# Two output projections in fp16 parts instead of fp32, and block scales moved to GpSimd, in a decoder layer

### What is the reference?

```python
# x, ctx: (128, 128, 256); H = 16 heads of 16; FFN width 704
x = layernorm(x + self_attention(x))          # ... context @ Wo.T + bo
x = layernorm(x + cross_attention(x, ctx))    # ... context @ Wout.T + bout
x = layernorm(x + ffn(x))

def fp4_quant_dequant(x):                     # blocks of 16 along the last axis
    scale = max(|xb|) / 6, at least 1e-12
    return nearest(_GRID, |xb / scale|) * sign(xb) * scale

def ffn(x):
    h = silu(fp4_linear(x, w_gate)) * fp4_linear(x, w_up)
    return fp4_linear(h, w_down)              # both operands through fp4_quant_dequant
```

### What does the change do?

Both output projections are computed from fp16 parts. Their weights are split during self-attention like the others, scaled by 16 (`W_SCALE`); the biases are scaled too, and the residual divides by 16. ScalarE's copy now makes the high part, and VectorE makes the low part from PSUM (`low_normalised`), for the self projection at the end of the step before. In the steps that have a cross context, the scales of h's blocks are computed by GpSimd (`scales_of_h`) and no longer by VectorE, which waits for GpSimd's previous ones before it overwrites the maxima.

```diff
-        wself16 = sb("wself16", [P, 2, 3, KC, D], F16)
-        wcross16 = sb("wcross16", [P, 2, 3, KC, D], F16)
+        wself16 = sb("wself16", [P, 2, 4, KC, D], F16)
+        wcross16 = sb("wcross16", [P, 2, 4, KC, D], F16)
...
-            t.cn = sb("cn_" + n, [P, KC, P])
+            t.cn = sb("cn_" + n, [P, 2, KC, P], F16)
...
             def by_token_biased(to, lhs, w, bias):
 
                 pe.matmul(to[:, 0:D], ones[:, :], bias, start=True, stop=False)
-                for c in range(KC):
-                    ins = pe.matmul(to[:, 0:D], lhs[:, c, :], w[:, c, :], start=False, stop=(c == KC - 1))
+                for n, (x_part, w_part) in enumerate(PARTS):
+                    for c in range(KC):
+                        ins = pe.matmul(to[:, 0:D], lhs[:, x_part, c, :], w[:, w_part, 3, c, :], start=False,
+                                        stop=(n == len(PARTS) - 1 and c == KC - 1))
                 return ins
...
+            pe.wait_ge(s["w_split"], 3 + 4 + 1)
             keys_values("attention")
...
                     pe.wait_ge(s["cn_o"], o + 1)
-                    by_token_biased(bank[1], no.cn, wself[:, 3, :, :], out_bias[:, 0, :]).then_inc(s["wo_o"], 1)
+                    by_token_biased(bank[1], no.cn, wself16, out_bias[:, 0, :]).then_inc(s["wo_o"], 1)
...
                     pe.wait_ge(s["cn_n"], cx + 1)
-                    by_token_biased(bank[2], nb.cn, wcross[:, 3, :, :], out_bias[:, 1, :]).then_inc(s["wo_n"], 1)
+                    by_token_biased(bank[2], nb.cn, wcross16, out_bias[:, 1, :]).then_inc(s["wo_n"], 1)
...
-                if 0 <= i - FIRST_CROSS < 3:
+                if 0 <= i - FIRST_CROSS < 4:
                     act.wait_ge(s["wcross_in"], 16)
                     high_weights(wcross16, wcross, i - FIRST_CROSS, 1)
+                if i - FIRST_CROSS == 4:
+                    high_weights(wself16, wself, 3, 1)
...
-                    act.activation(flat(t.cn[:, :, :]), src[:, 0:D], ACT.Copy).then_inc(s["cn_" + n], 1)
+                    act.activation(flat(t.cn[:, 0, :, :]), src[:, 0:D], ACT.Copy).then_inc(s["cn_high_" + n], 1)
...
+                def scales_of_h(half):
+                    at_least(pool, "hf" + str(half), ga)
+                    pool.tensor_scalar(hs[:, half, 0, :], hs[:, half, 2, :], 2.0 ** (H_BITS - 13) / 6.0,
+                                       TINY * 2 ** H_BITS, ALU.mult, ALU.max).then_inc(s["hscaled" + str(half)], 1)
...
                     pool.wait_ge(s["rnd0"], ga + 1)
-                    taken0 = mark(take_off(0))
+                    take_off(0)
+                    scales_of_h(0)
                     pool.wait_ge(s["rnd1"], ga + 1)
-                    taken1 = mark(take_off(1))
-                    ready(taken1)
+                    take_off(1)
+                    scales_of_h(1)
+                    pool.wait_ge(s["hscaled1"], ga + 1)
                     scale_h(1)
-                    ready(taken0)
+                    pool.wait_ge(s["hscaled0"], ga + 1)
                     scale_h(0)
...
-                if 0 <= part < 3:
+                if 0 <= part < 4:
                     low_weights(wcross16, wcross, part, 1, 4 + part)
+                if part == 4:
+                    low_weights(wself16, wself, 3, 1, 4 + part)
...
+            def low_normalised(t, n, src, tile):
+                dve.wait_ge(s["cn_high_" + n], tile + 1)
+                dve.tensor_tensor(flat(t.cn[:, 1, :, :]), src[:, 0:D], flat(t.cn[:, 0, :, :]), ALU.subtract)\
+                   .then_inc(s["cn_" + n], 1)
...
             low_keys_of_mem(range(2, 9))
+            low_normalised(no, "o", bank[1], 0)
             for r in range(STEPS):
...
-                    summed_o = residual(bank[1], x_o[:, o % 2, :], no)
+                    summed_o = residual(bank[1], x_o[:, o % 2, :], no, 1.0 / W_SCALE)
...
                     stats(no, "o", halves_o)
...
+                if cx is not None:
+                    low_normalised(nb, "n", bank[2], cx)
                 if ga is not None:
                     dve.wait_ge(s["h0"], ga + 1)
+                    at_least(dve, "hscaled0", ga)
                     round_h[0].maxima(hh[:, 0, :])
                     gated1 = times_gate(1)
                 if cx is not None:
                     dve.wait_ge(s["x1"], cx + 1)
                     dve.wait_ge(s["wo_n"], cx + 1)
-                    summed_n = residual(bank[2], x1[:, cx % 3, :], nb)
+                    summed_n = residual(bank[2], x1[:, cx % 3, :], nb, 1.0 / W_SCALE)
...
                 if ga is not None and cx is not None:
-                    at_least(dve, "hf0", ga)
-                    round_h[0].scales()
                     dve.wait_ge(s["h1"], ga + 1)
+                    at_least(dve, "hscaled1", ga)
                     round_h[1].maxima(hh[:, 1, :])
...
-                if ga is not None and cx is not None:
-                    at_least(dve, "hf1", ga)
-                    round_h[1].scales()
...
                 if ga is not None and cx is not None:
                     round_h[0].divide(hh[:, 0, :])
                     round_h[1].exponents()
+                nxt = tile_of(r + 1, NORM1)
+                if nxt is not None:
+                    low_normalised(no, "o", bank[1], nxt)
                 if dn is not None and cx is not None:
                     summed_f = output_sum()
```

More of the change, by code:

```diff
@@ L69 @@
     "mt_ps_a mt_a score_a0 score_a1 exp_a0 exp_a1 pv_a ct_a tok_a ctxn_a ctx_out0 ctx_out1 "
-    "x_in0 x_in1 att_in0 att_in1 cn_ps_o cn_o wo_o stat_o rstd_o shift_o x1 xt_ps_b xt_high_b xt_rest_b xt_b sums_done "
+    "x_in0 x_in1 att_in0 att_in1 cn_ps_o cn_high_o cn_o wo_o stat_o rstd_o shift_o x1 hscaled0 hscaled1 xt_ps_b xt_high_b xt_rest_b xt_b sums_done "
     "mem_in0 mem_in1 mem_in2 mem_in3 mem_high mem_split kv_ps kv_high k_low q_ps_b q_b q_rest_b q_low_b v_b max_ps_b0 max_ps_b1 max_b0 max_b1 mt_ps_b mt_b "
-    "score_b0 score_b1 exp_b0 exp_b1 pv_b ct_b tok_b ctxn_b cn_ps_n cn_n wo_n stat_n rstd_n "
+    "score_b0 score_b1 exp_b0 exp_b1 pv_b ct_b tok_b ctxn_b cn_ps_n cn_high_n cn_n wo_n stat_n rstd_n "
     "x2_norm xq_c xt_ps_c xt_high_c xt_rest_c xt_c gate0 up0 gate1 up1 tanh0 tanh1 h0 h1 rnd0 rnd1 hf0 hf1 "
@@ L1165, in _ @@
                     out_rows = small_sb[:, SMALL["bo"].start:SMALL["bout"].stop]
-                    dve.tensor_copy(flat(out_bias)[high, :], out_rows[high, :])
-                    link(dve.tensor_copy(out_high[low, :], out_rows[low, :]))
-                    dve.tensor_tensor(flat(out_bias)[low, :], out_rows[low, :], out_high[low, :], ALU.subtract)\
+                    dve.tensor_scalar(flat(out_bias)[high, :], out_rows[high, :], W_SCALE, None, ALU.mult)
+                    link(dve.tensor_scalar(out_high[low, :], out_rows[low, :], W_SCALE, None, ALU.mult))
+                    dve.scalar_tensor_tensor(flat(out_bias)[low, :], out_rows[low, :], W_SCALE, out_high[low, :],
+                                             ALU.mult, ALU.subtract)\
                        .then_inc(s["sums_done"], 1)
                 part = i - 1 - FIRST_CROSS
-                if 0 <= part < 3:
+                if 0 <= part < 4:
                     low_weights(wcross16, wcross, part, 1, 4 + part)
+                if part == 4:
+                    low_weights(wself16, wself, 3, 1, 4 + part)
                 if 0 <= p < PIECES:
```

### Where does the old version spend its time?

How to read it: one execution, slowest core, us unless ns; L and a number is a source line. 1 busy time by engine, 2 the same in 40 slices (tenths; PEclk the granted TensorE clock), 3 DMA queues, 4 the chain that set the end, 5 groups by cost and what they waited for, 6 DMA issues and landing times. The chain is left out here.

```text
span 446.4 us, 14661 instructions; the slowest of 8 cores (438.6 to 446.4 us)
## 1 busy us (share of the span) xinstructions
PE 402.1 (90%) x5856; PEld 292.8 (66%) x5856; DVE 356.1 (80%) x965; ACT 295.4 (66%) x597; POOL 141.5 (32%) x259
## 2 busy tenths in 40 slices
PE   6779999998999977789999999999999999998893
PEld 6457676676677865556767776777777777665362
DVE  3579999999974243687999999999999999998481
ACT  2668878789797657554676767676677767763022
POOL 3022322423211432013145325532543354234401
PEclk9699999999999999998999999999999999999699
DMA  7962131331222110000011011001100100000000
GB/s 158 306 205 28 13 73 15 66 69 15 33 54 26 38 40 14 22 25 26 2 37 37 2 38 37 14 25 37 37 14 26 37 13 2 13 14 13 1 13 24
DMA packets 42599, 18.58 MB, mean 42 GB/s; under 512 B 34082, under 2 KB 40482, under 8 KB 42404
## 3 DMA queue, kind: packets, MB, share of 16 engines
q1 hardware_dynamic: 42532, 17.64, 16.2%
HBM read 13.44 MB, written 4.19 MB: 40 GB/s over the span
## 5 line engine op out<-in xcount | busy, mean ns | idle before, releaser
L128 DVE TENSOR_REDUCE mx<-scores 128x8 bf16<-128x1024 f32 x64 | 75.9, 1210 | 1.4 <-PE scores L104 1.3
L104 PE MATMUL scores<-wgu,xqt 128*128 128x352 f16 x384 | 67.2, 313 | 0.0
L110 ACT ACTIVATE e<-scores 128x1024 f32<-128x1024 f32 x64 | 62.4, 1037 | 3.6 <-PE scores L104 2.7
L110 ACT ACTIVATE q<-work,qk_scale 128x256 f16<-128x256 f32 x96 | 41.9, 473 | 14.4 <-PE work L104 14.4
L104 PEld LDWEIGHTS scores<-wgu,xqt 128*128 128x128 f16 x384 | 35.8, 98 | 15.9
L134 POOL TENSOR_TENSOR var_f<-mv_f,eps 128x1 f32<-128x1 f32 x16 | 3.9, 246 | 122.8 <-DVE mv_f L113 122.8
L110 ACT ACTIVATE scores<-bias_kq 128x1024 f32<-128x1024 f32 x32 | 32.8, 1024 | 13.8 <-DVE mx L128 13.7
L110 ACT ACTIVATE hqt<-work 128x384 f16<-128x384 f32 x64 | 27.8, 487 | 14.9 <-PE work L104 14.9
L104 PE MATMUL work<-e,v 128*32 128x128 f32 x1024 | 36.5, 277 | 0.7 <-ACT e L110 0.7
L104 PE MATMUL work<-wdn,hqt 128*128 128x256 f16 x288 | 36.3, 273 | 0.0
L122 DVE SCALAR_TENSOR_TENSOR hh<-th,scores 128x352 f32<-128x352 f32 x32 | 16.7, 521 | 20.3 <-ACT th L110 20.3
(11 more groups left out here) (157 smaller groups left out, 1001.3 us busy)
## 6 DMA issues: line engine op xcount, KB each, us to landing
wraw<-w_ffn SPq DMA_DIRECT2D x3, 768.0 KB, 13.3
x_o<-x SPq DMA_DIRECT2D x16, 128.0 KB, 2.3
ctx_dram<-ctx SPq DMA_DIRECT2D x16, 128.0 KB, 3.3
wraw<-ctxt SPq DMA_DIRECT2D x4, 512.0 KB, 5.0
att<-ctx_dram SPq DMA_DIRECT2D x16, 128.0 KB, 2.1
out<-y_sb SPq DMA_DIRECT2D x16, 128.0 KB, 1.7
xt_a<-xt SPq DMA_DIRECT2D x3, 512.0 KB, 15.0
wcross<-w_cross SPq DMA_DIRECT2D x1, 1024.0 KB, 18.9
```

Source lines behind the costliest of these rows:

```text
L104: return self.carry(self.engine.matmul(*args, **kwargs))
L110: return self.carry(self.engine.activation(*args, **kwargs))
L128: return self.carry(self.engine.tensor_reduce(*args, **kwargs))
```

### How fast was the old version?

| | before |
|---|---|
| time, median of 3 runs | 446.03 us (445.58 to 446.25) |
| the profiled execution | 447.92 us, span of its slowest core 446.4 us |
| PE busy | 402.1 us (90%) |
| DVE busy | 356.1 us (80%) |
| ACT busy | 295.4 us (66%) |
| POOL busy | 141.5 us (32%) |

### Did it help?

The kernel now needs 1.5% more time.

| | before | after |
|---|---|---|
| time, median | 446.14 us (4 runs, 445.58 to 447.44) | 453.26 us (4 runs, 451.14 to 454.43) |
| ratio | 1 | 1.0148, 95% interval 1.0109 to 1.0186 |
| the profiled execution, span of its slowest core | 446.4 us | 451.3 us |

What follows compares the result with a forecast made beforehand. The prediction took a nearly full VectorE to bound the second half, one tile per 15.13 us. Projection savings and added waits cancel within about 0.2 us per tile, plus some tenths once: 445.8 us, between 441.5 and 451.0.

Steps and rivals of the forecast that it cites:

- together these cancel within about 0.2 us per tile: Second half: the projections' possible win and the longer waits on TensorE and ScalarE offset within about 0.2 us per tile.
- the slower case: Second half: low parts miss VectorE's waits, GpSimd's scales come late; 0.4 us more per tile, about 452 us; slower side 0.37.
- The step that held: VectorE: Second half: VectorE's net 0.52 us more per tile fits into 0.78 us of waits, by load alone.
- The rival cause: Rival theory of the follow-up runs: VectorE too full with two more low parts, TensorE standing on them; no chance given.
- the faster projections: TensorE, second half: six fp16 products take about 0.77 us instead of 1.03, saving 0.26 us for each of two projections.
- some tenths once: Ahead of the second half: two more weight splits cost some tenths of a us, once.

### Why was the prediction wrong: it mis-sized GpSimd's delay and missed the entry?

**The main cause** of the 453.26 us (446.14 before) is where the two scale computations stand in GpSimd's order, not how much work moved. They were put between the steps that round h, on the way to h's quantised values and to the shift that ScalarE waits for. That stretch of GpSimd grew from 3.49 to 4.36 us per tile. With the same two instructions moved into GpSimd's idle time, and all work of the change kept, the steady step went from 15.40 and 15.66 us in turn back to 15.12, ten steps from 155.18 to 151.32 us (151.33 before the change), and the time to 449.02 us, ratio 1.0046 (1.0023 to 1.0069) instead of 1.0148 (1.0109 to 1.0186). What is left of the loss is the low parts' cost ahead of the steady steps, below.

**The step that failed: "together these cancel within about 0.2 us per tile".** The prediction named the mechanism, ScalarE standing longer on GpSimd's shift and h's copies behind it, but let it cancel against the fp16 projections. One of its terms was too small and one was missing. Each scale was estimated at 0.3 us and took 0.30, but with the waits and starts around them the two cost 0.87, not 0.6. The missing one is h itself, which comes late the same way: with ScalarE's output normalisation moved behind h's copies, so that the shift held nothing up, the steady step was still 15.38 us, TensorE standing 0.39 us until GpSimd had finished h. Only the shift had been reckoned with. The shift is also the less urgent of the two: with the low parts alone ScalarE waited 1.13 us for it instead of 0.63, and the step was 15.12 us. The steady step grew by 0.39 us per tile (155.18 - 151.33 over ten), nearly the 0.4 us of the slower case that the prediction named beside its forecast: late scales, and low parts that don't fit VectorE's waits. That its 452 us lies near the measured time is in part luck: it counts 0.4 us on each of sixteen tiles, where ten steps lost 3.85 us and another 2.8 us came before them.

On the price of such an instruction the Trainium skill's page "GPSIMD Engine Reference", section "3.1 Elementwise — side-by-side cycle accounting", says that GpSimd has two software dispatch hops per instruction against VectorE's one. The trace agrees in that the same 128x22 operation took 0.154 us on VectorE and 0.301 us on GpSimd; what of it is dispatch, no run shows.

**The step that held: VectorE.** The prediction had the added low parts vanish in 0.78 us of waits for tanh per tile. With the low parts alone, and the scales left on VectorE, that engine was busy 146.07 instead of 140.27 of 150 us, and the step was 15.12 us. The rival cause, a VectorE too full, is refuted for the steady steps. Of the slower case the late scales were right and the low parts wrong.

**No win from the faster projections.** TensorE took 0.82 us per projection instead of 1.03, 0.21 less where 0.26 was reckoned, so 0.42 us per tile for both. In exchange TensorE then stood 0.46 us per tile on the cross projection's low part. These are equal within 0.04 us, as are the steps of 15.13 and 15.12 us. That the one eats the other is argued from these rows; no run took the wait away.

**What was missed: the entry.** The prediction charged some tenths once to the extra weight splits. At the steps of self-attention that hold them, ScalarE's copies of the maxima come 7.50 and 7.49 us apart, before and after alike, so they cost nothing there. Instead TensorE stood 2.1 us on the first tile's low part, which VectorE made behind other work. With the low parts alone the kernel took 449.44 us, ratio 1.0067 (1.0039 to 1.0095), though its steady step is unchanged; with that one low part moved ahead it took 447.82 us, ratio 1.0011 (0.9989 to 1.0034). From ScalarE's first copy of a context in this half to the second tile's residual it was 9.81 us before the change, 12.00 with the low parts alone and 9.76 with that one moved ahead, so the loss at the entry is gone with the stand. The steps in which the pipeline fills did not get shorter (66.65 against 65.15 us as means of the cores). There the granted clock is what differs: before, the second and third of these steps ran at 1.00 on all cores; with the low part ahead six of eight fell to 0.79 to 0.88 in one of them or in both, and the two others took 65.2 us, against 64.96 before at that clock.

**Both halves together.** In ten steady steps the scales alone cost 2.2 us, the low parts alone nothing, both 3.85. The traces suggest a shared slack: GpSimd had h ready 0.81 us ahead of TensorE's load before the change and 0.35 us ahead with the low parts alone, and the scales lengthen that stretch by 0.87 us. With both, the load came 0.07 us behind h. This is read from rows; no run changed the slack by itself. Over the whole kernel each half alone cost 0.67% and both 1.48% (1.09 to 1.86), which is not clearly more than their sum, as the scales alone lost another 1.26 us in the last tiles (66.42 against 65.16 us as means).

**Open.** Why the steps alternate in length, and why the granted clock falls in the filling steps on some cores and not on others. The two cures were not run together, so whether the change could be made to win is not known.

### What carries over to other kernels?

In this kernel, work moved to a mostly idle engine cost by its place in that engine's order, not by that engine's load: look for what that engine hands on behind the new instruction, and put it ahead of a wait instead. A term such as "the other engine may be late" has to be summed like the rest: the length of the engine's chain, the slack at each of its readers, and every reader, not only the one that shows a wait already. Where an operand gets a second producer, check the first and the last tiles too, since there the order of the producer's work is another than in the steady step.

### What was not expected of the hardware?

A single stand of TensorE of 2.1 us at the entry of the second half, on the low part of the first tile, was followed on five of eight cores by a granted clock of 0.79 to 0.90 over the stretch from 152 to 160 us (on one of them 0.50, which is 1.2 GHz, from 156 to 159 us, and 1.00, 2.4 GHz, in the 3 us behind), and on three cores by no change at all. Where it fell, the first tile's step took 8.7 us instead of 7.75. With the stand at 0.55 us no core lost its clock there. The Trainium skill's page "TensorE: Matmul & The Clock Gate", section "What's actually happening", says that the clock has just these two levels and that the engine's recent activity sets which. The two 3 us windows at 0.50 and 1.00 agree with the levels; that three cores kept their clock through the same stand shows that its length alone does not decide.

The control of the output's normalisation, moved behind h's copies in the kernel before, was expected to change nothing and took 444.72 us, ratio 0.9957 (0.9931 to 0.9982), with an unchanged steady step: the last tiles gained from it.
